# A megakernel's planned instruction order: one aging constant replaced by four and by an addition for each kind of step

## The chip, the cores and the metric

One core of one Trainium2 chip runs the whole program. The metric is the device time of one execution in microseconds; the time before is the median of 3 runs.

## The reference

The input is x, 16 samples of 128 tokens with 256 features, and a context of the same shape. Four layers add to x one after the other, each on a normalised copy:

```
x = x + cross_attention(ctx, layernorm(x))   # 16 heads of 16, causal mask
x = x + block(layernorm(x))                  # self attention with a gate and a scale per head, layernorm,
                                             # router over 8 experts: one expert (256 to 512, norm, gelu, to 256), layernorm
x = x + cross_attention(layernorm(x), ctx)   # rotary positions, causal mask, window of 128
x = x + adapter(layernorm(x))                # 8 of 32 adapters, summed with weights into one 256x256 matrix
```

Everything is float32. The order in which independent samples are computed does not change the result.

## The kernel before

**Steps and engines.** The program is one block with five in-order instruction streams: TensorE ("pe"), ScalarE ("act"), VectorE ("dve"), GpSimd ("pool") and the queue that issues most DMAs ("sp"). The work is cut into steps (engine, name, sample or tile, attention number). A sample's first layer has steps named a_ and b_ (a_T, a_kv, b_o, b_res), its second b_ and c_ (b_v to c_place, c_scatter), the third and fourth d_ and e_ (d_gather, d_scale, d_stat, d_T, d_q with a rotation on VectorE, line 1292, d_bias on GpSimd, line 868, then e_o, e_res, e_ffn, e_out). Each of the three attentions has the same core: `scores` on TensorE (four PSUM banks, called X), `scores` on VectorE (a maximum over 2048 columns, line 1304), `split` on GpSimd, `turn`, `cross` on TensorE (X again), `cross` on ScalarE (the exponentials, line 1157, two instructions) and `mix` on TensorE (line 971). X holds one thing at a time, so the 48 cores follow each other.

**The middle.** The router sorts the tokens by expert: when all 16 samples are routed and scattered to memory (`c_scatter`), 22 tiles of 128 tokens go through the experts, steps t_load, t_rows (transposes, line 881; the copy on ScalarE is line 1209), t_hid (line 1083), t_stat, t_rstd, t_norm, t_hT (line 881), t_gelu (line 1226), t_out (line 1093), t_stat2, t_rstd2, t_norm2, t_store. Then the rows are gathered back (`d_gather`), which needs all 22 tiles stored. The keys and values of the third attention depend on the context alone: steps g_v and g_k (line 889, weights w_kv), g_kT. They are free to run once the second attention's last `mix` is done, as their buffers lie where its exponentials were, and have to be over before the third attention's first exponentials. In the first half `keep_x` stores a sample's x to memory and `a_x` loads the next into its place. The samples 8 to 15 reuse the buffers of samples 0 to 7 in each half.

**The order.** `all_steps()` (line 124 on) lists every step with a cost in microseconds and what it must follow. `plan()` then walks through time with those costs: each of the five engines looks at its steps that have nothing left to wait for, keeps those that could start within 0.1 us (`soon`) of its earliest, and takes the one with the highest rank. The rank is the longest remaining path of costs to the end, less an aging term:

```
rest[key] = cost[key] + max([rest[k] + 0.15 for k in follow[key]] + [0.0])
...
rest = {k: v - age * k[2] for k, v in rest.items()}
```

with k[2] the number of the sample or tile and age 3.0 for all. The walk also hands out the four small PSUM banks (BANK), numbers the cores (NUMBER), and says who empties each bank (EMPTIED). It yields five fixed lists; `build()` writes each engine's stream in that order. On the chip nothing is chosen anew: a step that is late holds up what stands behind it on its engine. DMAs count as landed 2.6 us after their issue in the walk (LOAD).

Of the kernel before, what the change touches and what calls it, by code (L numbers as in the profile page):

```python
# [264 lines left out]
         (("act", "cross"), ("pe", "mix")))  # L265


def plan(s, soon, age, banks=4):

    cost, behind, reader = s.cost, s.behind, s.reader  # L270
    follow = {key: [] for key in cost}
    count = {}
    for key, before in behind.items():
        for k in before:
            follow[k].append(key)
        count[key] = len(before)

    rest, line = {}, [key for key in cost if not count[key]]
    left = dict(count)
    for key in line:  # L280
        for k in follow[key]:
            left[k] -= 1
            if not left[k]:
                line.append(k)
    assert len(line) == len(cost)
    for key in reversed(line):
        rest[key] = cost[key] + max([rest[k] + 0.15 for k in follow[key]] + [0.0])
    rest = {k: v - age * k[2] for k, v in rest.items()}
    left = count
    ready_at = dict(s.begin)  # L290
    free = {"pe": 0.0, "act": 0.0, "dve": 0.0, "pool": 0.0, "sp": 0.0}
    could = {e: [k for k in cost if k[0] == e and not left[k]] for e in free}
    order, ends = {e: [] for e in free}, {}
    number, turn_of = {}, {}
    x_free, x_held = 0.0, None
    bank_free = [0.0] * banks
    held = {}
    bank_of, emptied = {}, {}
    last, last_x = [None] * banks, None
    while any(could.values()):  # L300
        best = None
        for e in free:
            choice = []
            for key in could[e]:
                t = ready_at[key]
                c = (key[2], key[3])
                if key[1] in CORE and key[3] is not None and not (e == "pe" and key[1] == "scores"):
                    if turn_of.get((e, key[1]), 0) != number[c]:
                        continue
                    n = number[c]  # L310
                    for mine, his in PAIRS:
                        if (e, key[1]) == mine and n > 1 and turn_of.get(his, 0) < n - 1:
                            t = None
                    if t is None:
                        continue
                if e == "pe" and key[1] in ("scores", "cross"):
                    if x_held:
                        continue
                    t = max(t, x_free)
                elif e == "pe":  # L320
                    open_ = [f for f in bank_free if f is not None]
                    if not open_:
                        continue
                    t = max(t, min(open_))
                choice.append((max(t, free[e]), key))
            if not choice:
                continue
            first = min(t for t, _ in choice)
            t, key = max((c for c in choice if c[0] <= first + soon), key=lambda c: (rest[c[1]], c[1][1]))
            if best is None or t < best[0]:  # L330
                best = (t, key)
        if best is None:
            return None, 9999.0
        t, key = best
        e, name, b, a = key
        could[e].remove(key)
        end = t + cost[key]
        free[e] = end
        ends[key] = end
        order[e].append((name, b, a))  # L340
        if name == "scores" and e == "pe":
            number[b, a] = len(number)
        if name in CORE and a is not None:
            turn_of[e, name] = turn_of.get((e, name), 0) + 1
        if e == "pe":
            if name in ("scores", "cross"):
                x_held = key
                emptied[key] = last_x
            else:
                i = min((n for n in range(banks) if bank_free[n] is not None), key=lambda n: bank_free[n])  # L350
                bank_free[i] = None
                held[reader[key]] = i
                bank_of[key] = i
                emptied[key] = last[i]
        if (e, name) in (("dve", "scores"), ("act", "cross")):
            x_held, x_free, last_x = None, end + ANY_TO, key
        elif key in held:
            i = held.pop(key)
            bank_free[i], last[i] = end + ANY_TO, key
        for k in follow[key]:  # L360
            lag = LOAD if e == "sp" or name in ("d_gather", "c_scatter") else PE_TO if e == "pe" else ANY_TO
            ready_at[k] = max(ready_at[k], end + (0.03 if k[0] == e and lag != LOAD else lag))
            left[k] -= 1
            if not left[k]:
                could[k[0]].append(k)
    if len(ends) != len(cost):
        return None, 9999.0
    return (order, number, bank_of, emptied, ends), max(ends.values())


(ORDER, NUMBER, BANK, EMPTIED, _), SPAN = plan(all_steps(), 0.1, 3.0)


def numbered(order):
# [1301 lines left out]
```

How the kernel before makes its waits and increments, by code:

```python
def wait(eng, sem, value):  # L57
    if isinstance(value, int) and value <= 0:
        return
    eng.wait_ge(sem, value)
# [17 lines left out]
    def join(self):  # L79
        self.eng.wait_ge(self.sem, self.k)
# [565 lines left out]
            def reach(self, who, n):  # L646
                if self.seen.get(who, 0) < n:
                    self.eng.wait_ge(self.done[who], n)
                    self.seen[who] = n
# [8 lines left out]
            def loaded(self, sem, n):  # L658
                if n and self.seen.get(sem.name, 0) < n:
                    self.eng.wait_ge(sem, n)
                    self.seen[sem.name] = n
# [8 lines left out]
            def kept(u):  # L670
                sp.wait_ge(x_kept[u], 16 * NI)
                sp.wait_ge(cT_kept[u], 16 * NI)
                sp.wait_ge(scattered[u], 16 * NI)
# [1 line left out]
            def step(name, b, a):  # L676
# [9 lines left out]
                    sp.dma_start(cT_keep[b, :, :], cT[u]).then_inc(cT_kept[u], 16)  # L686
                elif name == "keep_x":
                    s.after("pool", "b_bias", b)
                    sp.dma_start(x_keep[b, :, :], xcur[u]).then_inc(x_kept[u], 16)
                elif name == "zero":
                    sp.wait_ge(consts, 1)
                    first, n = b * ZBLOCKS, min(ZBLOCKS, BLOCKS - b * ZBLOCKS)
                    sp.dma_start(sorted_x[first * P:(first + n) * P, :].rearrange("(n p) d -> p n d", p=P),
# [63 lines left out]
                    else:  # L757
                        s.after_all("pe", "t_hid")
                    sp.wait_ge(cT_kept[u], 16 * NI)
                    if b < G_LATE:
```

## Time and profile before

| | us |
|---|---|
| median of 3 runs | 683.42 (682.62 to 684.45) |
| the profiled execution | 685.89 |
| its span, first to last instruction | 684.2 |
| TensorE busy in it | 618.1 |
| VectorE, ScalarE, GpSimd busy | 444.7, 370.3, 267.7 |
| mean granted TensorE clock | 0.968 of 2.4 GHz |

The profiled execution's time is 1.69 us more than its span and 2.47 us above the median. The page's busy times are unions of instruction intervals; what an engine is not busy of a stretch is called idle here. The stages that the windows of the next sections cut out are: start (0 to 17 us), first two attentions (17 to 340), routing and the change to the tiles (340 to 384), tiles (384 to 498), the change to the third attention (498 to 545), third attention and adapter (545 to 672), end (672 to 684.2).

### The profile page before, as it was taken

The numbers are of one execution on the slowest core, as the hardware profiler recorded it, in microseconds if no ns is written. First come the engines' busy times: TensorE is split into PE (matmuls) and PEld (weight loads), VectorE is DVE, ScalarE is ACT, GpSimd is POOL, SyncE is SP. The second block draws the span as 40 slices with busy tenths as digits, with TensorE's granted clock in tenths as the row PEclk, the third lists the DMA queues.
The fourth block names the chain that finished last, engine by engine and source line by source line (L and its number), as shares of the span: only waits on it lengthen the run. The fifth ranks groups of instructions, "written<-read, shape, count | busy, mean of one in ns | idle before, by whom it ended". The sixth has DMA issues, their size and how long they took to land.

```text
span 684.2 us, 20065 instructions
## 1 busy us (share of the span) xinstructions
PE 618.1 (90%) x7944; PEld 471.3 (69%) x7944; DVE 444.7 (65%) x1309; ACT 370.3 (54%) x835; POOL 267.7 (39%) x646
## 2 busy tenths in 40 slices
PE   3999999999899999999978899999937899989996
PEld 3877777888778777788856566665824566766664
DVE  2636665578873555556888588666758766888543
ACT  1655545655446555565521667677762556665443
POOL 5243232222240222211231475666458855443322
PEclk9999999999999999999988999999977799999998
DMA  7998954651210200000115747454031111010000
GB/s 195 316 298 289 305 184 155 199 159 20 70 57 17 73 17 10 17 25 2 43 47 159 231 138 199 132 155 120 29 109 33 34 32 50 27 55 3 17 18 31
DMA packets 63316, 69.60 MB, mean 102 GB/s; under 512 B 10480, under 2 KB 55160, under 8 KB 63224
## 3 DMA queue, kind: packets, MB, share of 16 engines
q1 hardware_dynamic: 60728, 63.81, 30.3%
q0 software_dynamic: 1536, 4.33, 2.0%
q8 instruction: 63, 1.03, 0.6%
q10 hardware_dynamic: 960, 0.20, 0.1%
q14 instruction: 29, 0.24, 0.1%
HBM read 40.83 MB, written 30.47 MB: 104 GB/s over the span
## 4 chain that ended last, share of the span: by engine, by line
PE 72%; ACT 10%; DVE 5%; POOL 4%; issue 4%; DMA 4%; ACTq 1%; POOLq 0%; SPq 0%; DVEq 0%
PE ps L889 18%; PE ps L881 9%; PE ps L896 9%; PE ps L958 8%; PE ps L939 7%; PE ps L971 7%; PE ps L1093 5%; ACT pts L1157 5%; PE ps L1083 4%; PE ps L917 3%; PE ps L954 2%; ACT arenas L1226 2%; DMA x_keep<-arenas 1%; DMA arenas<-in_x 1%; DVE negmax L1304 1%
## 5 line engine op out<-in xcount | busy, mean ns | idle before, releaser
L1304 DVE TENSOR_REDUCE negmax<-ps 128x16 f32<-128x2048 f32 x48 | 109.9, 2290 | 63.9 <-PE ps L939 63.9
L1157 ACT ACTIVATE pts<-ps 128x1024 f32<-128x1024 f32 x96 | 93.1, 1022 | 69.5 <-PE ps L958 69.2
L881 PE MATMUL ps<-ident,arenas 128*128 128x128 f32 x452 | 74.7, 280 | 17.4 <-ACT arenas L1246 11.8
L881 PEld LDWEIGHTS ps<-ident,arenas 128*128 128x128 f32 x452 | 53.7, 143 | 35.6 <-ACT arenas L1246 12.2
L784 POOL TENSOR_TENSOR rstd<-mv,minus_half 128x1 f32<-128x1 f32 x64 | 37.0, 578 | 84.9 <-DVE mv L1270 84.5
L800 POOL CAST parts<-negmax 128x16 bf16<-128x16 f32 x48 | 10.2, 212 | 140.2 <-DVE negmax L1304 140.2
L1093 PE MATMUL ps<-w,arenas 128*128 x176 | 42.8, 387 | 4.0 <-ACT arenas L1226 3.5
L958 PE MATMUL ps<-arenas 32*128 32x128 f32 x960 | 44.4, 302 | 0.0
L954 PE MATMUL ps<-maxT,sel 32*128 32x128 bf16 x768 | 44.3, 218 | 0.0
L1093 PEld LDWEIGHTS ps<-w,arenas 128*128 128x128 f32 x176 | 32.0, 190 | 15.5 <-issue 11.9
L1083 PE MATMUL ps<-w,arenas 128*128 x88 | 41.3, 596 | 0.4 <-DVE arenas L1453 0.2
L1226 ACT ACTIVATE arenas<-ps,arenas 128x128 f32<-128x128 f32 x88 | 33.0, 461 | 14.1 <-PE ps L881 14.0
L958 PEld LDWEIGHTS ps<-arenas 32*128 32x128 f32 x960 | 38.2, 190 | 0.5
L1219 ACT ACTIVATE arenas<-arenas,tile_nmr,tile_rstd 128x512 f32<-128x512 f32 (+1 forms) x44 | 30.6, 716 | 14.1 <-POOL tile_nmr L789 13.7
L889 PE MATMUL ps<-w_kv,pts 128*128 128x256 f32 x128 | 35.5, 412 | 2.5 <-ACT kv L1129 1.6
L1162 ACT COPY arenas<-ps 128x512 f32<-128x512 f32 x30 | 17.6, 587 | 33.4 <-PE ps L971 33.2
L939 PE MATMUL ps<-arenas 32*128 32x256 f32 x480 | 34.7, 403 | 0.5 <-ACT pts L1157 0.5
L784 POOL TENSOR_TENSOR tile_rstd<-tile_mv,minus_half 128x1 f32<-128x1 f32 x44 | 24.8, 564 | 23.5 <-DVE tile_mv L1270 23.5
L1187 ACT COPY arenas<-ps 128x256 f32<-128x256 f32 x60 | 23.0, 385 | 14.6 <-PE ps L881 14.2
L889 PEld LDWEIGHTS ps<-w_kv,pts 128*128 128x128 f32 x128 | 24.0, 202 | 8.1 <-ACT kv L1129 3.4
L1266 DVE BATCH_NORM_STATS2 stats<-arenas 128x6 f32<-128x256 f32 x50 | 21.2, 424 | 10.8 <-DMA arenas<-in_x 10.0
L954 PEld LDWEIGHTS ps<-maxT,sel 32*128 32x128 bf16 x768 | 20.5, 95 | 11.0 <-issue 9.7
(330 smaller groups left out, 1518.6 us busy)
## 6 DMA issues: line engine op xcount, KB each, us to landing
sorted_x<-zeros SPq DMA_DIRECT2D x29, 528.0 KB, 5.9
arenas<-table SPq DMA_DIRECT2D x22, 388.5 KB, 3.3
w<-in_w SPq DMA_DIRECT2D x16, 512.0 KB, 4.9
arenas<-sorted_x SPq DMA_DIRECT2D x22, 132.0 KB, 2.5
sorted_x<-arenas SPq DMA_DIRECT2D x22, 128.0 KB, 2.4
c_in<-in_ctx SPq DMA_DIRECT2D x16, 128.0 KB, 2.9
table<-in_b SPq DMA_DIRECT2D x1, 2048.0 KB
pts<-cT_keep SPq DMA_DIRECT2D x16, 128.0 KB, 2.7
```

Of the source, the lines that this page charges most:

```text
L784: return pool.tensor_tensor(dst[:, :], mv[:, 2:3], minus_half[:, :], ALU.pow)
L881: last = pe.transpose(dst[:, n * P:(n + 1) * P], x, ident[:, :])
L889: last = pe.matmul(dst, xT[:, c * P:(c + 1) * P], w[:, c, :], start=(c == 0), stop=(c == C - 1))
L896: last = pe.matmul(dst[:, n * P:(n + 1) * P], w[:, c, n * P:(n + 1) * P], xT[:, c * P:(c + 1) * P], start=(c == 0), stop=(c == C - 1))
L939: ins = pe.matmul(X[r][:, c * 2 * P:(c + 1) * 2 * P], qT[u][rows, c * P:(c + 1) * P], kexp[u][rows, c, :, :].rearrange("p h k -> p (h k)") ...
L954: pe.matmul(X[r][:, g * P:(g + 1) * P], sel[rows, g, :], maxT[n % 2][rows, :], start=(a == 1), stop=True, skip_group_check=True)
L958: ins = pe.matmul(X[r][:, g * P:(g + 1) * P], kexp[u][rows, c, h, :], qT[u][rows, c * P:(c + 1) * P], start=False, stop=True, skip_group_c ...
L971: ins = pe.matmul(m[VW * j:VW * (j + 1), g * P:(g + 1) * P], v[:, VSTEP * h:VSTEP * h + VW], pts[n % 2][:, (r * 4 + k) * P:(r * 4 + k + 1) ...
L1083: ins = pe.matmul(m, xeT[v][:, c * P:(c + 1) * P], w1[:, c, bass.ds(expert[v] * F, F)], start=(c == 0), stop=(c == C - 1))
L1093: ins = pe.matmul(m[:, 0:D], hT[v][:, c * P:(c + 1) * P], w2_by_e[:, c, bass.ds(expert[v], 1), :].rearrange("p o n -> p (o n)"), start=(c ...
L1157: ins = act.activation(pts[n % 2][:, k * 8 * P:(k + 1) * 8 * P].rearrange("p (a k) -> p a k", a=2), x_all4[:, 2 * k:2 * k + 2, :], ACT.Exp ...
L1304: s.end(dve.tensor_reduce(negmax[n % 2][:, :, :], x_all4.rearrange("p r (g k) -> p r g k", g=4), AX.X, ALU.max, negate=True))
```

## The change

No step, cost or dependence is altered, and no instruction is added or taken away. The rank gets four aging constants, by part of the work (t_ steps 1.25, g_ steps 4.75, third attention and what follows 4.25, the rest 3.0), and an addition for each (engine, name, attention number), from -30 to +46, found by a random climb over the walk. `part_of` tells the part. The walk, run with the new ranks, gives the five lists anew, and with them bank numbers and core numbers.

```diff
--- before.py
+++ after.py
@@ -265,7 +265,47 @@
          (("act", "cross"), ("pe", "mix")))
 
 
-def plan(s, soon, age, banks=4):
+AGE = {"a": 3.0, "t": 1.25, "g": 4.75, "e": 4.25}
+BIAS = {
+    ("act", "a_T", None): 9.0, ("act", "a_cT", None): -8.0, ("act", "a_kv", None): -11.0, ("act", "b_T", None): 14.0, ("act", "b_k", None): 4.0,
+    ("act", "b_oT", None): 15.0, ("act", "b_qT", None): 25.0, ("act", "b_v", None): 6.0, ("act", "c_gate", None): 1.0, ("act", "c_oT", None): -5.0,
+    ("act", "c_x1T", None): 24.0, ("act", "cross", 0): 6.0, ("act", "cross", 1): -12.0, ("act", "cross", 2): 21.0, ("act", "d_T", None): -14.0,
+    ("act", "d_kx", None): 10.0, ("act", "d_norm", None): 10.0, ("act", "d_qT", None): 6.0, ("act", "e_T", None): 22.0,
+    ("act", "e_norm", None): -13.0, ("act", "e_oT", None): 2.0, ("act", "g_kT", None): 5.0, ("act", "g_v", None): -21.0, ("act", "mix", 1): -15.0,
+    ("act", "mix", 2): -26.0, ("act", "t_gelu", None): -4.0, ("act", "t_norm", None): -6.0, ("act", "t_norm2", None): -12.0,
+    ("act", "t_rows", None): 46.0, ("act", "t_weigh", None): -24.0, ("act", "turn", 0): 3.0, ("act", "turn", 1): 1.0, ("act", "turn", 2): 11.0,
+    ("dve", "a_norm", None): 1.0, ("dve", "a_q", None): 8.0, ("dve", "a_stat", None): 3.0, ("dve", "b_norm", None): -3.0, ("dve", "b_o", None): 6.0,
+    ("dve", "b_q", None): 23.0, ("dve", "b_res", None): -4.0, ("dve", "b_stat", None): -15.0, ("dve", "c_o", None): 6.0, ("dve", "c_out", None): 9.0,
+    ("dve", "c_stat", None): 1.0, ("dve", "c_sum", None): 2.0, ("dve", "d_q", None): 3.0, ("dve", "d_stat", None): -18.0,
+    ("dve", "e_ffn", None): 17.0, ("dve", "e_o", None): 5.0, ("dve", "e_res", None): 19.0, ("dve", "e_stat", None): -16.0, ("dve", "g_k", None): 4.0,
+    ("dve", "ids", None): -16.0, ("dve", "m_add", None): 5.0, ("dve", "m_row", None): 16.0, ("dve", "r_count", None): 11.0,
+    ("dve", "scores", 0): 20.0, ("dve", "scores", 1): 3.0, ("dve", "scores", 2): 43.0, ("dve", "t_hid", None): -18.0, ("dve", "t_out", None): 4.0,
+    ("dve", "t_stat", None): 8.0, ("dve", "t_stat2", None): 29.0, ("dve", "w_fold", None): 14.0, ("dve", "w_fold3", None): -1.0,
+    ("dve", "z_fold", None): -6.0, ("pe", "a_cT", None): 4.0, ("pe", "a_q", None): 1.0, ("pe", "b_T", None): 43.0, ("pe", "b_o", None): -1.0,
+    ("pe", "b_qT", None): -1.0, ("pe", "c_logits", None): 4.0, ("pe", "c_o", None): 2.0, ("pe", "c_oT", None): 26.0, ("pe", "c_out", None): 2.0,
+    ("pe", "c_place", None): -12.0, ("pe", "c_x1T", None): -1.0, ("pe", "cross", 0): -1.0, ("pe", "cross", 1): 1.0, ("pe", "cross", 2): 22.0,
+    ("pe", "d_T", None): -1.0, ("pe", "d_q", None): -10.0, ("pe", "d_qT", None): 6.0, ("pe", "e_T", None): -1.0, ("pe", "e_ffn", None): 12.0,
+    ("pe", "e_oT", None): 2.0, ("pe", "e_res", None): -1.0, ("pe", "g_k", None): -1.0, ("pe", "g_kT", None): 1.0, ("pe", "m_row", None): -4.0,
+    ("pe", "mix", 1): -1.0, ("pe", "mix", 2): 1.0, ("pe", "r_count", None): -14.0, ("pe", "scores", 0): -2.0, ("pe", "scores", 1): -1.0,
+    ("pe", "scores", 2): 18.0, ("pe", "t_hid", None): -2.0, ("pe", "t_rows", None): 8.0, ("pe", "turn", 0): 7.0, ("pe", "turn", 2): 1.0,
+    ("pe", "w_fold", None): -2.0, ("pe", "w_fold3", None): 13.0, ("pool", "a_bias", None): -1.0, ("pool", "a_rstd", None): -12.0,
+    ("pool", "b_bias", None): -13.0, ("pool", "b_rstd", None): -11.0, ("pool", "c_rstd", None): 1.0, ("pool", "c_scatter", None): -29.0,
+    ("pool", "d_bias", None): 5.0, ("pool", "d_gather", None): -30.0, ("pool", "d_rstd", None): -1.0, ("pool", "d_scale", None): -6.0,
+    ("pool", "e_bias", None): 3.0, ("pool", "e_rstd", None): -3.0, ("pool", "g_one", None): 21.0, ("pool", "split", 0): 7.0,
+    ("pool", "split", 1): 1.0, ("pool", "split", 2): 15.0, ("pool", "t_bias", None): 5.0, ("pool", "t_rstd", None): 20.0,
+    ("pool", "t_rstd2", None): 4.0, ("sp", "a_c", None): -5.0, ("sp", "a_x", None): -1.0, ("sp", "d_x", None): 1.0, ("sp", "e_out", None): 20.0,
+    ("sp", "g_c", None): 28.0, ("sp", "keep_c", None): 37.0, ("sp", "keep_x", None): -22.0, ("sp", "m_load", None): -1.0, ("sp", "r_o3", None): -4.0,
+    ("sp", "rows", None): -13.0, ("sp", "t_load", None): -7.0, ("sp", "table", None): 34.0, ("sp", "w_down", None): 3.0, ("sp", "w_kv3", None): 29.0,
+    ("sp", "w_o3", None): 2.0, ("sp", "w_q3", None): -25.0, ("sp", "w_up", None): -10.0, ("sp", "zero", None): 8.0,
+}
+
+
+def part_of(key):
+
+    return "t" if key[1][:2] == "t_" else "g" if key[1][:2] == "g_" else "e" if key[3] == 2 or key[1][:2] in ("d_", "e_") else "a"
+
+
+def plan(s, soon, banks=4):
 
     cost, behind, reader = s.cost, s.behind, s.reader
     follow = {key: [] for key in cost}
@@ -285,7 +325,7 @@
     assert len(line) == len(cost)
     for key in reversed(line):
         rest[key] = cost[key] + max([rest[k] + 0.15 for k in follow[key]] + [0.0])
-    rest = {k: v - age * k[2] for k, v in rest.items()}
+    rest = {k: v - AGE[part_of(k)] * k[2] + BIAS.get((k[0], k[1], k[3]), 0.0) for k, v in rest.items()}
     left = count
     ready_at = dict(s.begin)
     free = {"pe": 0.0, "act": 0.0, "dve": 0.0, "pool": 0.0, "sp": 0.0}
@@ -368,7 +408,7 @@
     return (order, number, bank_of, emptied, ends), max(ends.values())
 
 
-(ORDER, NUMBER, BANK, EMPTIED, _), SPAN = plan(all_steps(), 0.1, 3.0)
+(ORDER, NUMBER, BANK, EMPTIED, _), SPAN = plan(all_steps(), 0.1)
 
 
 def numbered(order):
```

## Rows read from the trace of the kernel before

**Rows 1.** The page, part 1: busy time, share of the span, instructions.
```profile
PE 618.1 (90%) x7944; PEld 471.3 (69%) x7944; DVE 444.7 (65%) x1309; ACT 370.3 (54%) x835; POOL 267.7 (39%) x646
```

**Rows 2.** Windows by stage: length, then busy (count) per engine, clock, DMA, GB/s.
```profile
0.00:17.00 17.00, 6.64 (x27) 5.09 (x28) 4.05 (x21) 2.98 (x7) 9.87 (x47) 1.00 0.72 195
17.00:340.00 323.00, 314.58 (x4827) 253.60 (x4826) 199.48 (x555) 177.04 (x413) 86.43 (x235) 0.99 0.37 118
340.00:384.00 44.00, 35.34 (x168) 26.21 (x167) 36.52 (x161) 10.33 (x33) 10.48 (x23) 0.88 0.42 131
384.00:498.00 114.00, 108.64 (x466) 75.38 (x467) 81.12 (x261) 80.75 (x187) 67.39 (x148) 1.00 0.46 137
498.00:545.00 47.00, 28.67 (x319) 18.85 (x321) 32.76 (x81) 22.75 (x47) 36.34 (x61) 0.75 0.20 58
545.00:672.00 127.00, 117.07 (x2125) 87.87 (x2119) 86.70 (x220) 73.84 (x145) 53.86 (x128) 1.00 0.09 28
672.00:684.20 12.20, 7.17 (x27) 4.32 (x25) 4.04 (x14) 2.59 (x6) 3.33 (x7) 0.76 0.13 43
```

**Rows 3.** Waits of TensorE over the span: total us, times, longest.
```profile
PE ps L881 <- ACT arenas L1246: 11.8, 2, 10.5
PE ps L917 <- ACT pts L1157: 9.7, 13, 1.7
...
PE ps L1093 <- ACT arenas L1226: 3.5, 7, 1.3
```

**Rows 4.** TensorE's timeline, last tiles and the gap: start, us, line, count [idle before].
```profile
485.24 1.89 PE L889 MATMUL ps<-w_kv,pts 128*128 128x256 f32 x8
...
488.91 0.60 PE L881 MATMUL ps<-ident,arenas 128*128 128x128 f32 x4
489.35 1.89 PE L889 MATMUL ps<-w_kv,pts 128*128 128x256 f32 x8
...
493.03 0.60 PE L881 MATMUL ps<-ident,arenas 128*128 128x128 f32 x4
...
495.41 1.89 PE L1093 MATMUL ps<-w,arenas 128*128 x8
...
511.97 0.66 PE L881 MATMUL ps<-ident,arenas 128*128 128x128 f32 x2 [10.47 <-ACT arenas L1246]
```

**Rows 5.** TensorE's timeline after the gap: one projection at either clock.
```profile
513.09 2.07 PE L889 MATMUL ps<-w_q,arenas 128*128 128x256 f32 x4 [0.46 <-ACT arenas L1184]
...
519.05 1.03 PE L889 MATMUL ps<-w_q,arenas 128*128 128x256 f32 x4
```

**Rows 6.** ScalarE's timeline, the exponentials of four cores of the third attention.
```profile
577.85 1.94 ACT L1157 ACTIVATE pts<-ps 128x1024 f32<-128x1024 f32 x2 [1.47 <-PE ps L958]
...
585.96 1.94 ACT L1157 ACTIVATE pts<-ps 128x1024 f32<-128x1024 f32 x2 [1.27 <-PE ps L958]
...
590.11 1.94 ACT L1157 ACTIVATE pts<-ps 128x1024 f32<-128x1024 f32 x2 [0.52 <-PE ps L958]
...
612.66 1.94 ACT L1157 ACTIVATE pts<-ps 128x1024 f32<-128x1024 f32 x2 [1.91 <-PE ps L958]
```

**Rows 7.** Lines 868 and 1292: shortest, median, longest ns of one.
```profile
L868 POOL TENSOR_TENSOR arenas<-arenas,r_o x10: 717/792/947, 522.2 to 604.3; 128x256 f32<-128x256 f32 x10
...
L1292 DVE TENSOR_TENSOR arenas<-arenas,rope x10: 424/426/887, 516.2 to 614.5; 128x256 f32<-128x256 f32 x10
```

**Rows 8.** Groups of instructions: busy us, mean ns of one, idle before.
```profile
L1304 DVE TENSOR_REDUCE negmax<-ps 128x16 f32<-128x2048 f32 x48 | 109.9, 2290 | 63.9 <-PE ps L939 63.9
L1157 ACT ACTIVATE pts<-ps 128x1024 f32<-128x1024 f32 x96 | 93.1, 1022 | 69.5 <-PE ps L958 69.2
...
L1209 ACT COPY arenas<-ps 128x256 f32<-128x256 f32 x22 | 8.2, 377 | 6.0 <-PE ps L881 6.0
```

**Rows 9.** The chain of waits, a reload of x: start, us, what.
```profile
65.25 4.75 DMA x_keep<-arenas
70.01 4.34 DMA arenas<-in_x
```

## The prediction

> **What bounds the kernel now.** I began with the page's busy times [rows 1]: TensorE is busy for 618.1 of 684.2 us, and no other engine for more than 65%. The change adds and removes no instruction, so it can only move the 66.1 us in which TensorE is idle, and whatever its matmuls cost above their full-clock time. The windows by stage [rows 2] show where these lie; idle is the length less TensorE's busy time: start 10.4, first two attentions 8.4 of 323, change to the tiles 8.7 of 44, tiles 5.4 of 114, change to the third attention 18.3 of 47, third attention 9.9 of 127, end 5.0. The first two attentions are 97% full; what is to be had lies mostly behind 340 us. The granted clock falls in the same two changes, to 0.88 and 0.75 on average. Then I read TensorE's waits [rows 3]: one wait of 10.5 us makes most of the idle time at 500 us, 13 waits for the exponentials make 9.7, and 7 for the experts' gelu 3.5.
>
> Does the walk describe this chip? Its costs agree with the groups [rows 8]: it has 2.32 us for VectorE's maximum, the trace 2.29; 2.1 for a core's exponentials, the trace two of 1.02; and 0.39 for the copy of t_rows, the trace 0.38. It knows nothing of the clock, and a DMA lands after 2.6 us in it, where the reload of x took 4.75 and 4.34 [rows 9]. So an order that is better in the walk should mostly be better here, with a loss where the chip departs from it.
>
> **The change part by part.** Ranks decide only between steps that could start within 0.1 us of each other. I took the old lists and compared both rankings at every choice. TensorE has 764 steps, 698 were taken from several, and 351 of these would now go another way; of ScalarE's 590 steps 60, of VectorE's 518 45, of GpSimd's 322 11, of the DMA queue's 216 11. The edit acts mostly on TensorE. Five terms:
>
> *Last tiles.* The old ranks put the leftover key and value work in between: g_v of sample 12 had rank 9 and t_out of tile 21 rank 5. Now they have -12 and 42, as the tiles age by 1.25 instead of 3 and the g_ steps by 4.75. In the trace [rows 4] two projections of 1.89 us together stand at 485.24, ahead of the transposes of the last tile but one (488.91), and another two at 489.35, ahead of those of the last tile (493.03); its t_out starts at 495.41. It ends at 497.30, the leftovers behind it at 501.50, and TensorE stands idle for 10.47 us until 511.97, since the third attention waits for the last tile's store. Those two pairs stand in the last tile's way for up to 3.8 us; behind t_out they would fill the gap at no cost. I take -3.5, as the ranks leave no doubt and both pairs are in its way. Bounds: -3.8, and 0 where the last tile is late for another reason. Late next is its normalisation, store and gather, which no rank shortens.
>
> *Restart.* Of the 18.3 idle us 10.5 are that gap; 7.9 follow it. Matmuls are slow there: a projection took 2.07 us at 513.09 and 1.03 at 519.05 [rows 5], so 1.2 and 2.4 GHz. The new ranks lift the core (VectorE's scores by 43, TensorE's cross by 22, split by 15), and put d_bias ahead of d_gather or d_scale in 8 of GpSimd's choices, though d_bias is needed only much later. One costs 0.73 to 0.79 us [rows 7]. Bounds: -7.9 (all idle time goes) and +6.3 (8 x 0.79 all on the path). GpSimd is busy for 36.3 of 47 us here, which speaks for little gain; I take -1.5.
>
> *Change to the tiles.* 8.7 us idle and a lower clock, while VectorE is busy for 36.5 of 44 us with the last samples' normalisation and routing: it leads there. The new order puts w_fold3 (one projection, 1.03) and c_sum, c_o ahead. Bounds: -8.7 and +1.0. Few of VectorE's choices change (18 from 320 to 360 us of the walk), and its work stays. I take -2.0.
>
> *Third attention.* X holds one core at a time, and exponentials follow each other every 8.11 us (577.85, 585.96) [rows 6]. After 590.11 the next come at 612.66: 22.55 us, 14.4 more than a beat, of which 4.0 come back as the core before came 4.15 after its forerunner; 10.4 us of X are lost while samples 8 to 15 wait for the buffers of 0 to 7. The new ranks lift what frees them (e_ffn by 12 on TensorE and 17 on VectorE, e_res by 19, e_T by 22), but lower e_norm (-13), e_stat (-16) and what fills them (d_q -10, d_stat -18, d_gather -30). TensorE does other work in that break, and has only 9.9 us idle in the stage, so that bounds the gain: -9.9. The loss is bounded by the 10.4 us of a second such break. I take -2.0, as the additions pull both ways.
>
> *First two attentions, tiles apart from their end, start and end.* 8.4 us idle in 323 and 5.4 in 114, at full clock: 0, hidden by TensorE's own queue. If the cover goes, the price is a late x: 4.75 and 4.34 are 3.9 us over two landings of 2.6, and keep_x loses 22. Bounds: -8.4 and +3.9 for the first, -5.4 and +8.3 (below) for the second. Start (constants) and end (the last sample's chain) have an order that dependences give: 0.
>
> Sum: -3.5 - 1.5 - 2.0 - 2.0 = -9.0. Against the profiled execution, span 684.2 becomes 675.2, and with 1.69 around it 676.9; this execution lies 2.47 above the median, so 674.4 for the median of 683.42. About 0.3% (2.1 us) is what a measurement here can tell from no change.
>
> **The rivals.**
> *ScalarE holds back the tiles (slower).* Its t_rows gains 46 (tile 21 now has 97, t_gelu of tile 0 has 120, of tile 10 only 71). In the old lists 22 of its choices would now take a t_rows ahead of a t_norm, t_norm2 or t_gelu. TensorE already waits 7 times for the gelu [rows 3]. Each costs 0.377 us [rows 8]: 8.3 us if all fall on the path, and the gain at the last tiles goes too. With the other stages kept at -4.0 (restart at 0): 683.4 + 8.3 - 4.0 = 687.7. It decides once over a third of them delay a gelu for which TensorE waits. Against it: ScalarE is busy for 81 of 114 us, so most land in its idle time, and an early t_rows gives TensorE its next t_hid. 14%.
>
> *Nothing to tell.* The orders swap within slack, and what the walk gains is lost where its DMA and GpSimd times are short: 683.4. For it: 97% fullness before 340 us. 11%.
>
> *The walk's gain arrives in full.* Half of the idle time of each stage that ranks can touch: 3.9 + 4.3 + 5.0 + 4.2 and the 3.8 of the last tiles are 21.2, so 662.2. For it: the good costs; against it: the same engine choices decide 18 idle us of which 10 are one chain. 12%.
>
> *GpSimd and VectorE collide.* Line 1292 takes 426 ns and at times 887, line 868 717 and at times 947 [rows 7]: they hold each other up. If the 8 early d_bias meet the rotations in the restart, each adds 0.46 to VectorE: 3.7, so 678.1. 8%. The Trainium skill, SBUF — State Buffer, section SBUF: two separate sides, says that a VectorE instruction with two SBUF inputs and a GpSimd one that reads SBUF lock each other out for the whole instruction, whoever starts first. By that rule, the trace agrees in kind: the longest rotation step is a short one plus less than one d_bias.
>
> **How the numbers follow.** The forecast, a part of each gain, has 55% (its own range 668 to 681). Faster by over 0.3%: 0.55 + 0.12 + 0.08 = 0.75; within: 0.11; slower: 0.14. The range goes from 663, just above the full gain, to 685, which leaves most of the slower case out and little else.
>
> **What the new profile would show.** Right: the last t_out comes 3 us earlier against the stage's start, with more projections behind it, and a gap under 7.5 us; TensorE's idle total falls from 66 to about 57; its busy time stays at 618 but for the clock. Right for the third attention: the longest pause between exponentials is under 22.5 us. Wrong: more waits for line 1226 than 3.5 us, or d_bias ahead of the first d_scale. The forecast fails if the idle time only changes its stage, or if reloads of x come to stop TensorE before 340 us.

## The result and the profile after

The changed kernel takes 656.78 us (median of 4 runs, 655.39 to 659.66) against 683.64 (4 runs): a ratio of 0.9613 with a 95% interval of 0.9575 to 0.9652. That is 26.9 us, three times the 9.0 us of the forecast, and below its range. The profiled execution has a span of 656.1 us and a mean granted clock of 0.979.

The page's busy times, which answer to [rows 1]:

```profile
PE 609.0 (93%) x7944; PEld 471.8 (72%) x7944; DVE 445.5 (68%) x1309; ACT 370.5 (56%) x835; POOL 269.8 (41%) x646
```

TensorE's busy time fell from 618.1 to 609.0 and its idle time (span less busy time) from 66.1 to 47.1. To see where, I cut both traces at the same events instead of the same times: the first t_hid, the end of the last t_out, the first d_q, the first and the last exponentials of the third attention, the end. Windows of the kernel before (length, then busy time and count of TensorE, its weight loads, VectorE, ScalarE, GpSimd; clock; DMA share; GB/s):

```profile
17.00:380.40 363.40, 347.08 (x4984) 278.46 (x4983) 232.77 (x709) 185.87 (x441) 94.97 (x253) 0.98 0.37 118
380.40:497.30 116.90, 110.78 (x474) 76.13 (x474) 83.73 (x265) 82.24 (x191) 69.34 (x152) 1.00 0.47 139
497.30:513.09 15.79, 3.88 (x19) 2.59 (x17) 7.52 (x26) 10.85 (x24) 9.67 (x14) 0.72 0.39 118
513.09:535.38 22.29, 17.55 (x167) 11.42 (x168) 19.42 (x44) 6.62 (x15) 18.20 (x30) 0.74 0.12 31
535.38:668.84 133.46, 121.90 (x2211) 90.60 (x2210) 91.53 (x226) 77.44 (x152) 61.05 (x142) 0.99 0.10 29
668.84:684.20 15.36, 10.28 (x70) 7.03 (x70) 5.66 (x21) 4.27 (x11) 4.61 (x9) 0.81 0.10 34
```

The same windows of the changed kernel:

```profile
17.00:371.70 354.70, 345.40 (x4993) 282.45 (x4992) 234.29 (x714) 186.58 (x443) 95.23 (x253) 0.98 0.39 122
371.70:473.16 101.46, 100.22 (x433) 68.28 (x432) 75.12 (x241) 80.14 (x182) 70.03 (x151) 1.00 0.52 157
473.16:491.56 18.40, 11.32 (x54) 8.72 (x52) 15.61 (x46) 13.32 (x32) 11.38 (x18) 0.93 0.38 118
491.56:508.70 17.14, 12.74 (x159) 8.74 (x159) 15.68 (x36) 5.38 (x12) 15.30 (x25) 0.88 0.14 36
508.70:640.35 131.65, 123.41 (x2217) 92.02 (x2217) 95.08 (x234) 77.96 (x154) 63.35 (x146) 1.00 0.10 29
640.35:656.10 15.75, 9.28 (x70) 6.57 (x70) 5.59 (x21) 4.27 (x10) 4.61 (x9) 0.89 0.10 34
```

The lengths change by -8.7 (17 us to the first t_hid), -15.4 (tiles), +2.6 (to the first d_q), -5.2 (to the first exponentials), -1.8 (third attention) and +0.4 (end): -28.1. The tiles are the largest part. TensorE has 433 matmuls in them instead of 474, and idles for 1.2 us instead of 6.1. The work that left them stands mostly right behind, where it had been idle. The projections of the keys and values alone (line 889, in the changed kernel line 929), in the tiles before and after:

```profile
380.40:497.30 116.90, 15.22 (x62) 10.96 (x62) 1.00 0.47 139
371.70:473.16 101.46, 7.37 (x29) 4.92 (x29) 1.00 0.52 157
```

So 7.9 of the 15.4 us are projections that left the tiles, 4.9 are idle time that went, and the rest is other work that left with them. Behind the tiles stand 40 of these matmuls instead of 12. The changed kernel's TensorE timeline there:

```profile
462.82 1.89 PE L1133 MATMUL ps<-w,arenas 128*128 x8
...
469.32 3.84 PE L1133 MATMUL ps<-w,arenas 128*128 x16
472.99 0.38 PE L921 MATMUL ps<-ident,pts 128*128 128x128 f32 x2
473.21 3.62 PE L929 MATMUL ps<-w_kv,pts 128*128 128x256 f32 x16
...
487.36 0.44 PE L921 MATMUL ps<-ident,pts 128*128 128x128 f32 x2 [2.90 <-DVE pts L1334]
490.44 0.66 PE L921 MATMUL ps<-ident,arenas 128*128 128x128 f32 x2 [2.64 <-ACT arenas L1286]
```

Up to 472.99 us the last tiles' products follow each other with nothing between but their transposes (in [rows 4] two key and value projections stood between each pair). From 473.21 the projections of the keys and values (w_kv) fill what was the gap, and the one wait of 10.47 us has become one of 2.90 and one of 2.64 with work between. The waits say the same; rows of TensorE's waits, which answer to [rows 3]:

```profile
PE ps L957 <- ACT pts L1197: 4.9, 8, 1.3
...
PE ps L921 <- DVE pts L1334: 3.2, 2, 2.9
PE ps L921 <- ACT arenas L1286: 2.6, 1, 2.6
...
PE ps L1133 <- ACT arenas L1266: 0.6, 1, 0.6
```

The wait for the gelu fell from 3.5 us to 0.6. That for the exponentials fell from 9.7 to 4.9, while at the same line the waits for VectorE's maximum rose from 2.1 to 4.4. As the filler runs on, the granted clock keeps 0.93 and 0.88 in the two windows after the tiles, where it had 0.72 and 0.74. If the clock has only its two levels, the mean of 0.968 means 2 x 0.032 x 684.2 = 44 us at 1.2 GHz before, and 0.979 means 28 us after. Work of 16 us at the lower level takes 8 at the higher, so the clock can account for most of the 9.1 us of busy time (an estimate, for a TensorE that works through them).

### The profile page after: what moved, and what is told of

It reads as the page before. It is cut to its first block, busy times and chain, and to the rows that moved or that the text cites. A ratio compares the mean times of both kernels' runs of the same rounds, so it can differ in the third digit from the quotient of the medians.

```text
span 656.1 us, 20093 instructions
## 1 busy us (share of the span) xinstructions
PE 609.0 (93%) x7944; PEld 471.8 (72%) x7944; DVE 445.5 (68%) x1309; ACT 370.5 (56%) x835; POOL 269.8 (41%) x646
## 4 chain that ended last, share of the span: by engine, by line
PE 78%; ACT 8%; DVE 6%; issue 2%; POOL 2%; DMA 2%; ACTq 1%; SPq 0%; POOLq 0%
PE ps L929 20%; PE ps L921 10%; PE ps L936 9%; PE ps L998 8%; PE ps L979 7%; PE ps L1011 6%; PE ps L1133 6%; PE ps L1123 5%; ACT pts L1197 4%; PE ps L957 3%; PE ps L994 2%; DVE negmax L1344 2%; DMA x_keep<-arenas 1%; POOL rstd L824 1%; DMA arenas<-in_x 1%
## 5 line engine op out<-in xcount | busy, mean ns | idle before, releaser
L921 PE MATMUL ps<-ident,arenas 128*128 128x128 f32 x452 | 77.3, 281 | 3.7 <-ACT arenas L1286 2.6
L921 PEld LDWEIGHTS ps<-ident,arenas 128*128 128x128 f32 x452 | 53.6, 142 | 27.5 <-issue 16.3
L824 POOL TENSOR_TENSOR tile_rstd<-tile_mv,minus_half 128x1 f32<-128x1 f32 x44 | 26.6, 605 | 17.3 <-DVE tile_mv L1310 17.2
L1202 ACT COPY arenas<-ps 128x512 f32<-128x512 f32 x30 | 17.6, 587 | 22.6 <-PE ps L1011 22.4
L1227 ACT COPY arenas<-ps 128x256 f32<-128x256 f32 x60 | 22.2, 378 | 10.1 <-PE ps L921 10.1
```

What stands on the lines that cost most here:

```text
L824: return pool.tensor_tensor(dst[:, :], mv[:, 2:3], minus_half[:, :], ALU.pow)
L921: last = pe.transpose(dst[:, n * P:(n + 1) * P], x, ident[:, :])
```

## The experiments

I ran twelve kernels. Each changes only AGE and BIAS in the changed kernel's file; with AGE at 3.0 throughout and BIAS empty the lists are those of the kernel before. The theories at the start: **walk** (what the planner's walk gains, the chip gains), **leftovers** (my forecast's: key and value steps get out of the last tiles' way), **chance** (differences of a few us in the walk are lost on the chip). In the table the walk's ratio is the end of its walk over that of the kernel before (673.2 in its own units), the measured one comes with its interval. A ratio is taken against executions of the kernel before from the same round: their medians were 683.64 us for the change, 686.55 for e1 to e4, 685.18 for e5 to e8 and 688.59 for e9 to e12, so times of different rounds are compared by ratio.

| kernel | walk | measured | interval |
|---|---|---|---|
| the change | 0.966 | 0.9613 | 0.9575 to 0.9652 |
| e1_t_age | 0.985 | 0.9834 | 0.9752 to 0.9916 |
| e2_g_last | 0.996 | 0.9934 | 0.9905 to 0.9963 |
| e3_first_half | 0.990 | 0.9856 | 0.9783 to 0.9929 |
| e4_third_att | 0.993 | 0.995 | 0.9912 to 0.9988 |
| e5_no_cross | 1.003 | 1.0101 | 1.0058 to 1.0144 |
| e6_g_first | 0.974 | 0.9732 | 0.9706 to 0.9759 |
| e7_t_age_4 | 1.007 | 1.0126 | 1.0086 to 1.0166 |
| e8_climb | 0.955 | 0.964 | 0.9604 to 0.9676 |
| e9_feed | 0.995 | 0.9956 | 0.9921 to 0.9991 |
| e10_drain | 0.991 | 0.9876 | 0.9804 to 0.9947 |
| e11_mix | 0.959 | 0.9619 | 0.9557 to 0.968 |
| e12_climb_b | 0.957 | 0.9555 | 0.9495 to 0.9615 |

The walk's ratio lies in the interval for nine of the thirteen, and is off by at most 0.009 (e8_climb). Where a difference is smaller than its interval, the table does not decide.

**e1_t_age.** One number.

```diff
-AGE = {"a": 3.0, "t": 3.0, "g": 3.0, "e": 3.0}
+AGE = {"a": 3.0, "t": 1.25, "g": 3.0, "e": 3.0}
 BIAS = {}
```

> Old ranks with one number changed: tiles age by 1.25 instead of 3.0, no additions. Walk theory (what the planner's walk gains, the chip gains): its walk ends 10.3 earlier than that of before, all of it in the tile stage, so about 673, with the stretch from the first t_hid to the last t_out down from 116.7 to about 106. Leftover theory (the tiles gain because key and value steps are ranked behind them; my forecast's term): tiles are lifted over most g_ steps here too, by up to 37, but only what stands in the last tile's way counts, so -3.5: 680. Chance theory (a rank change below some 10 us in the walk is lost in the chip's own timing): 683 plus or minus 3.

Measured: 674.77 us, ratio 0.9834. Its windows of the tiles and to the first d_q:

```profile
377.90:483.09 105.19, 102.94 (x444) 70.97 (x444) 78.68 (x250) 81.14 (x184) 69.91 (x151) 1.00 0.53 154
483.09:500.42 17.33, 10.04 (x49) 7.83 (x48) 14.69 (x41) 12.84 (x30) 9.78 (x16) 0.93 0.38 112
```

The tiles take 105.2 us instead of 116.9: one number of the 143 gives 11.7 us where all of them give 15.4, and leaves 49 matmuls for the gap instead of 19. Of the 11.7 us, 5.8 are key and value projections that left the tiles (38 of their matmuls there instead of 62, 9.4 us instead of 15.2) and 3.9 are idle time. TensorE's timeline in the middle of the tiles, e1_t_age (L1093 is t_hid, L1103 t_out there):

```profile
421.20 3.60 PE L1093 MATMUL ps<-w,arenas 128*128 x8
...
425.57 3.69 PE L1093 MATMUL ps<-w,arenas 128*128 x8
...
437.74 1.89 PE L1103 MATMUL ps<-w,arenas 128*128 x8
439.47 0.60 PE L891 MATMUL ps<-ident,arenas 128*128 128x128 f32 x4
439.91 1.89 PE L1103 MATMUL ps<-w,arenas 128*128 x8
```

and of the kernel before (L1083 t_hid, L1093 t_out):

```profile
437.36 1.99 PE L1093 MATMUL ps<-w,arenas 128*128 x8
439.19 1.88 PE L1083 MATMUL ps<-w,arenas 128*128 x4
440.90 1.89 PE L1093 MATMUL ps<-w,arenas 128*128 x8
...
445.00 1.03 PE L889 MATMUL ps<-w_kv,pts 128*128 128x256 f32 x4
```

Before, t_out and t_hid take turns, and a key or value projection (445.00) steps in when no tile is ready: the t_out behind it, at 446.77, still waits 0.30 us for its gelu. With the smaller aging TensorE makes four t_hid close together (421.20 and 425.57, two tiles each), takes turns twice (not shown), and from 437.74 to 448 makes five t_out with nothing but transposes between.

**e2_g_last.** The leftovers alone.

```diff
-BIAS = {}
+BIAS = {(g_v, g_k, g_kT on pe, act, dve): -40.0}
```

> Old ranks, only the key and value steps g_v, g_k, g_kT lowered by 40 on all engines. Leftover theory: most of the tile stage's 15 us comes back, at least the 3.5 us of the forecast; 668 to 680. Walk theory: the walk gains 3.0, so 680, and the tile stage stays at about 113 us, because the filler was taken only where no tile step was ready. Chance theory: 683 plus or minus 3.

Measured: 680.7, ratio 0.9934. The windows of the tiles and of the time to the first d_q:

```profile
378.30:492.68 114.38, 108.52 (x463) 73.96 (x462) 81.52 (x260) 80.91 (x188) 70.04 (x152) 1.00 0.49 145
492.68:509.07 16.39, 6.09 (x32) 4.63 (x29) 10.00 (x32) 11.73 (x27) 9.55 (x14) 0.81 0.38 110
```

The tiles get 2.5 us shorter. My term of -3.5 was a fair size for what it described, but what it described is a small part of the tiles' gain. With the old order of the tiles the leftovers theory falls: a key or value step was mostly taken because no tile step was ready, and ranking it lower does not make one ready. The walk of the kernel before has 23 such steps on TensorE among the tiles, and at 17 of them no tile step could have started; with the -40 it still has 19.

**e3_first_half and e4_third_att.** The additions (and for e4 the aging) of one part of the work each.

```diff
-BIAS = {}
+BIAS = {the additions for a_, b_, c_ and cores 0 and 1}        # e3
+BIAS = {the additions for d_, e_ and core 2}; AGE["e"] = 4.25  # e4
```

> New additions only for the steps of the first two attentions (a_, b_, c_ and their cores); all aging 3.0. Walk theory: the walk gains 6.8 (7.5 at the last mix of the second attention), so 675 to 676, and the stretch from 17 us to that mix falls from 322 by about 8 to 11. Forecast theory (nothing to be had where TensorE is 97 percent busy): 683, or at most a few us less. If TensorE's busy time in that stretch also falls by about 6 with the same instructions, busy time holds hidden stalls.

> New aging (4.25) and additions only for the third attention and the adapter. Walk theory: the walk gains 4.6, so 678. Forecast theory: -2.0 to -3.5, 680 to 681.5. Chance theory: 683 plus or minus 3. If all three parts (tiles, first half, third attention) add up to more than 20 of the 26.9 us, the stages gain separately.

Measured: 677.64 (0.9856) and 684.63 (0.995). Windows of e3_first_half: 17 us to the last mix of the second attention, and on to the first t_hid.

```profile
17.00:327.13 310.13, 307.10 (x4811) 251.24 (x4810) 197.64 (x553) 176.47 (x411) 86.09 (x234) 1.00 0.39 123
327.13:373.10 45.97, 38.93 (x174) 30.11 (x173) 35.05 (x157) 9.44 (x30) 9.11 (x19) 0.74 0.37 115
```

The first t_hid is at 373.1 instead of 380.4: 7.3 us from a stage that I had called full (by single executions, of which the last section has the spread). The last mix of the second attention comes at 327.1 instead of 339.2; 4.8 of these 12 us go back before the tiles, at a granted clock of 0.74. The walk had 7.5 units for that mix. TensorE's busy time up to it falls by 6.7 us at a count of 4811 instead of 4821, but up to the first t_hid only by 1.1, so most of it is work that moved behind the mix and not a stall hidden in busy time. Windows of e4_third_att: from the last mix to the first t_hid, and the restart.

```profile
338.46:383.30 44.84, 35.88 (x164) 27.52 (x165) 34.11 (x156) 9.57 (x30) 8.70 (x19) 0.81 0.35 111
516.01:535.53 19.52, 14.36 (x160) 9.81 (x160) 18.23 (x42) 5.52 (x13) 15.17 (x26) 0.76 0.14 36
```

The restart takes 19.5 us instead of 22.3; the third attention itself 133.8 against 133.5 (at a clock of 0.97 against 0.99), so this trace shows no gain there from its own additions. The ratios of e1, e3 and e4 multiply to 0.9644, against 0.9613 of the whole. That fits stages that gain nearly separately, though the intervals leave the product uncertain by about 0.01.

**e5_no_cross.** The changed kernel without one addition.

```diff
-    ("pe", "cross", 2): 22.0,
```

> The changed kernel without one addition, TensorE's cross of the third attention (+22). Its scores keep +18 and so outrank it: five to seven cores run their scores before the first cross, and X is held by one kind after the other. Walk theory: the walk ends 24.8 later than that of the changed kernel (675.1 against 650.3), nearly all of it after the last tile, so about 681 to 683 here, the first exponentials about 19 later against the first d_q. Chance theory, and my forecast's view that the additions only pull both ways for a few us: 657 to 665.

Measured: 691.08, ratio 1.0101: slower than before the change, and 33 us behind the changed kernel by the ratios (0.049 of 683.6), where the walk had 24.8. Windows of the restart and the third attention:

```profile
491.20:533.42 42.22, 28.58 (x316) 18.01 (x316) 33.27 (x66) 9.75 (x24) 34.02 (x64) 0.78 0.12 33
533.42:674.31 140.89, 119.23 (x2060) 87.06 (x2060) 77.07 (x202) 74.54 (x143) 43.72 (x106) 0.95 0.07 22
```

The stages up to the first d_q (491.2) are as in the changed kernel; then the first exponentials take 42.2 us to come instead of 17.1, and the stage behind them 140.9 instead of 131.7. scores alone keeps its +18, overtakes cross and takes X: in TensorE's list six cores now have their scores ahead of the first cross, instead of two. Kernels with neither addition, as the one before, take 22 us here. So the values are no list of small gains: this one balances another. The third attention's clock of 0.95 instead of 1.00 may hold some of what the walk did not foresee; no run separates it.

**e6_g_first.** The changed kernel with all g_v, g_k and g_kT raised by 40.

```diff
-    ("pe", "g_k", None): -1.0, ("dve", "g_k", None): 4.0, ...
+    ("pe", "g_k", None): 39.0, ("dve", "g_k", None): 44.0, ...
```

> The changed kernel with g_v, g_k, g_kT raised by 40 on every engine, so that key and value steps compete with the tiles again. Leftover theory: the gap of 10 us opens again and the tile stage grows by up to 10: 668 to 672. Walk theory: the walk ends 5.5 later, 6.5 of it in the tiles, so 662 to 664.

Measured: 665.96, ratio 0.9732. Windows of the tiles and to the first d_q:

```profile
372.90:481.41 108.51, 104.90 (x453) 71.89 (x452) 79.81 (x255) 81.53 (x185) 71.17 (x151) 1.00 0.51 150
481.41:497.48 16.07, 5.03 (x26) 3.69 (x23) 9.06 (x31) 11.64 (x26) 10.15 (x17) 0.75 0.41 121
```

In the changed kernel's surroundings the filler's rank is worth 7.1 us in the tiles (108.5 against 101.5), of which 2.3 come back in a shorter gap, and TensorE waits 9.46 us there in one piece again. So the leftovers are worth little in the old order and more in the new one. The time is above the 662 to 664 of the walk theory and below the 668 to 672 of the other; the walk's ratio of 0.974 is met. From the first d_q on, TensorE's list differs from the changed kernel's in three steps, yet the restart takes 19.2 us at a clock of 0.76 instead of 17.1 at 0.88.

**e7_t_age_4.** The other way.

```diff
-AGE["t"] = 3.0
+AGE["t"] = 4.0
```

> Old ranks, tiles age by 4.0 instead of 3.0, no additions: the opposite way from the change. Walk theory: the walk ends 4.4 later than that of before, so 0.5 to 1.5 percent slower than before (687 to 693), the stretch of the tiles 121 instead of 117, as the oldest tile is drained before new ones are fed. Chance theory: within 3 us of before on either side.

Measured: 693.75, ratio 1.0126. Windows of the tiles and to the first d_q:

```profile
380.50:503.42 122.92, 115.88 (x489) 77.30 (x488) 86.88 (x270) 83.48 (x194) 70.52 (x151) 1.00 0.46 132
503.42:519.71 16.29, 0.70 (x3) 0.29 (x2) 6.30 (x21) 10.19 (x21) 9.83 (x16) 0.63 0.38 114
```

The tiles take 122.9 us, and TensorE is busy for 0.7 of the 16.3 us behind them: no filler is left, and the clock falls to 0.63. Chance does not explain this: the walk had the sign of a slower kernel and about half of its size (0.7% against 1.3%), and 4.5 of the tiles' 6.0 us.

**e9_feed and e10_drain.** Is it that new tiles are fed ahead of older ones' output products?

```diff
-BIAS = {}
+BIAS = {(pe, t_rows), (pe, t_hid), (sp, t_load): +10}   # e9, AGE["t"] = 3.0
+BIAS = {(pe, t_out), (pe, t_hT): +20}                   # e10, AGE["t"] = 1.25
```

> Old ranks and aging; only t_rows and t_hid on TensorE and t_load raised by 10, so that new tiles are fed ahead of older ones' output products: t_hid is on average 2.5 tiles ahead of t_out, as with tile aging 1.25 alone (2.4; before 1.9). Feeding theory (tile aging 1.25 helps because new tiles are fed first): the tile stretch falls to about 105, as in e1_t_age, so 0.983 to 0.985 of before. Walk theory (only the whole order counts, and no single trait of it): the walk gains 3.7, so 0.993 to 0.996 and a tile stretch of about 113.

> Tiles age by 1.25 as in e1_t_age, but t_out and t_hT are raised by 20 on TensorE, so that the output products of loaded tiles go first and t_hid leads by only 1.5 tiles. Feeding theory: nothing is left of the gain, 0.997 to 1.01. Walk theory: the walk gains 6.1, so 0.989 to 0.992, the tile stretch about 111.

Measured: 0.9956 and 0.9876. The tiles' window of e9_feed, then that of e10_drain:

```profile
380.10:492.66 112.56, 109.38 (x474) 76.40 (x474) 83.45 (x265) 82.93 (x191) 70.55 (x152) 1.00 0.51 145
```

```profile
379.70:490.53 110.83, 106.90 (x454) 72.49 (x454) 81.61 (x255) 80.83 (x186) 70.09 (x151) 1.00 0.53 147
```

e9_feed has the lead of t_hid over t_out that e1_t_age has, and 4.3 of its 11.7 us; e10_drain has less lead than the kernel before, and keeps 6.1. Feeding first is a part of it at best. The walk foresaw both (0.995, 0.991; tiles of 113.0 and 110.5). One trait goes with the rest: in e9_feed as many key and value projections stay in the tiles as before (62 matmuls), in e10_drain 46, in e1_t_age 38. What in the order under aging 1.25 lets them leave I could not isolate.

**e8_climb, e11_mix, e12_climb_b.** Climbing on.

```diff
-BIAS = {the change's}
+BIAS = {40 minutes further along the same random climb}                 # e8; e12 with other draws
+BIAS = {e8's for a_, b_, c_, t_, g_; the change's for d_, e_, core 2}   # e11
+AGE = {a: 3.0; t, g, e: 1.75, 5.0, 5.0 in e8; 1.75, 5.0, 4.25 in e11; 0.5, 4.5, 4.25 in e12}
```

> A further random climb of 40 minutes over the same walk, begun from the changed kernel's numbers; all steps and costs as they are. Its walk ends at 643.2, 7.1 before that of the changed kernel. Walk theory: 648 to 651 here (a ratio of about 0.989 to the changed kernel). If climbing further only fits the walk's errors: 654 to 660, no better than the changed kernel.

> The further climbed numbers of e8_climb for the first two attentions, the tiles and the key and value steps, the changed kernel's for the third attention. Its walk ends at 645.4, 4.9 before that of the changed kernel. e8_climb lost against its walk in the restart and the third attention (stretches of 19.5, 19.2 and 133.4 where the changed kernel has 18.4, 17.1 and 131.7). If that loss lies in the order of the third attention: 0.956 to 0.960 of before. If the loss comes from the clock and the early end of the fillers, whatever the order: 0.961 to 0.965.

> A second climb over the same walk with other random draws, begun from the changed kernel's numbers, walk's end 644.4 (changed kernel 650.3). Walk theory: 0.955 to 0.958 of before. If e8_climb's loss against the walk is what further climbing gives in general: 0.960 to 0.966, again no better than the changed kernel.

Measured: 0.964, 0.9619 and 0.9555, where the change has 0.9613; all intervals overlap with the change's. The walk had promised 7.1, 4.9 and 5.9 units more. e8_climb lies outside what the walk asked; e12_climb_b lies inside (0.955 to 0.958), and for e11_mix and e12_climb_b the interval covers both ranges, so these two decide nothing. e8_climb's windows to the first d_q and the restart:

```profile
471.07:490.54 19.47, 12.93 (x61) 9.80 (x59) 17.54 (x50) 14.41 (x34) 12.33 (x18) 0.86 0.40 119
490.54:509.72 19.18, 14.43 (x159) 9.43 (x159) 15.38 (x29) 5.11 (x11) 14.65 (x24) 0.78 0.13 37
```

Its two windows take 38.7 us against 35.5 in the changed kernel, at a clock of 0.86 and 0.78 instead of 0.93 and 0.88. The walk knows no clock; that this is where e8_climb loses its gain is argued from these windows and not tested by itself. e11_mix has the restart in 17.9 us and 0.88 again, but loses it in the third attention (133.6) and before the tiles (a clock of 0.77 there). e12_climb_b is the lowest ratio of all, and no version is shown to beat the changed kernel.

## Why the prediction was wrong

- **What bounds the kernel:** right. Both kernels run the same instructions, and most of the gain (19.0 of 28.1 us of span) is idle time of TensorE; the other 9.1 us are busy time, which the forecast left at 618 "but for the clock".
- **The walk as a guide:** right in words, and then not used. The forecast said that what is better in the walk should mostly be better here, but sized its terms by single waits in the old trace. Their sum of 9.0 had no part in which many small exchanges add up. The walk's own end, 650.3 units instead of 673.2, would have given 660.2 us.
- **Last tiles, -3.5 with a bound of -3.8:** this step failed. It followed the last tile back over two projections and took that for the whole. The stage gave 15.4, or 12.8 with the 2.6 by which the time behind it grew. The rest of the stage was put at 0, "hidden by TensorE's own queue", with a bound of -5.4, its idle time. That bound was wrong in kind: e1_t_age shows that key and value work can leave the stage for the gap behind it, so the stage can shrink by more than it idles. A fairer bound for stage and gap together is the idle time of both, 6.1 + 11.9 = 18.0 us by the windows above, and the term that was mis-sized by most is this one: 11.7 us from one aging constant.
- **First two attentions and change to the tiles, 0 and -2.0:** -8.7 measured, -7.3 by e3_first_half alone. 97% fullness was read as nothing to be had; of the 8.4 us of idle time up to the last mix e3_first_half keeps 3.0, and of the 16.3 up to the first t_hid 10.1.
- **Restart, -1.5 with a bound of -7.9:** gap and restart together went from 38.1 to 35.5 us although 35 more matmuls run in the gap; -5.2 for the restart alone. The bound by idle time was wrong in kind here too: TensorE idles for 4.7 us in the restart before and 4.4 after, and what fell is its busy time, from 17.6 to 12.7 us, with 8 matmuls fewer and at a clock of 0.88 instead of 0.74. e4_third_att has 2.8 of the 5.2 at a clock of 0.76. The other 2.4 go with the clock, as e6_g_first suggests (19.2 us at 0.76 with nearly the same list). The forecast gave the clock no price of its own.
- **Third attention, -2.0:** -1.8, and that is luck. Six runs have the old lists for the third attention and what follows (e1, e2, e3, e7, e9, e10), and it took them 131.3 to 135.4 us; e4_third_att, e11_mix and e6_g_first have nearly the new ones and took 133.8, 133.6 and 131.9. So no run shows that this order gained 1.8 us. Weighing the additions one by one by their sign misled, as e5_no_cross shows. The order did do one thing that was forecast: the break between exponentials that I had measured at 22.55 us is split in two. ScalarE's timeline of the changed kernel:

```profile
566.30 1.91 ACT L1197 ACTIVATE pts<-ps 128x1024 f32<-128x1024 f32 x2
...
581.51 1.94 ACT L1197 ACTIVATE pts<-ps 128x1024 f32<-128x1024 f32 x2 [0.81 <-PE ps L998]
...
587.21 1.91 ACT L1197 ACTIVATE pts<-ps 128x1024 f32<-128x1024 f32 x2
...
599.79 1.94 ACT L1197 ACTIVATE pts<-ps 128x1024 f32<-128x1024 f32 x2 [1.47 <-PE ps L998]
```

  The longest pause is now 15.2 us (566.30 to 581.51), and another of 12.6 follows.
- **The signs.** The forecast's signs of being right all came (a shorter gap, less idle time, a pause under 22.5 us) and its signs of being wrong did not, although its sum was a third of the gain: they told the direction and not the size.
- **The rivals.** ScalarE holding back the tiles: it did not, the wait for the gelu fell to 0.6 us. Nothing to tell: no. The walk's gain in full (12%, 662.2): nearest, and still 5 us above the median; it was worked out from half of each stage's idle time, with the tiles bounded as above, and not from the walk. GpSimd and VectorE colliding: d_bias did move ahead of gathers, though not of the first d_scale, and the rotations were not hit. Line 1292 is line 1332 in the changed kernel (shortest, median and longest ns, first and last start). What was hit is the instruction behind a rotation, line 1334:

```profile
L1332 DVE TENSOR_TENSOR arenas<-arenas,rope x10: 424/425/426, 494.7 to 598.5; 128x256 f32<-128x256 f32 x10
...
494.66 0.42 DVE L1332 TENSOR_TENSOR arenas<-arenas,rope 128x256 f32<-128x256 f32 x1
495.12 0.83 DVE L1334 TENSOR_TENSOR arenas<-arenas,w 128x256 f32<-128x256 f32 x1
...
494.72 2.51 POOL L908 TENSOR_TENSOR arenas<-arenas,r_o 128x256 f32<-128x256 f32 x3
```

  The rotation began 0.06 us before GpSimd's three additions (d_bias) and kept its 0.42 us. The additions took 2.51 us, where three alone take about 3 x 0.72, and the next instruction on VectorE took 0.83 instead of 0.42. By the section SBUF: two separate sides of the Trainium skill's page SBUF — State Buffer, the one of two such instructions that starts first has the shared port for its whole length and the other is blocked. The trace agrees with that here. The early d_bias did not make this worse than it was: in the restart before, three of VectorE's instructions in a row (520.78 to 523.4 us) took over 0.8 us each.

## What to carry to other kernels

Where a change is a new answer of a planner, compare its model with the trace stage by stage; if they agree to a few per cent, the model's own gain is a better forecast than any walk along single waits, and the idle time of one stage is no bound where filler can move to the next. That rests on thirteen orders of one program. A busy share of 97% still leaves idle time that an order can win, and work that may run anywhere belongs into the longest gap. Once the model's gain per step is below its own errors (here perhaps the clock behind a gap), climb no further without measuring.

## What the runs showed of the hardware

- The same instruction order took 377.9, 380.4 and 383.3 us to the first t_hid in the profiled executions of e1_t_age, the kernel before and e4_third_att, whose lists are the same up to there (e7_t_age_4, e9_feed and e10_drain, with the same lists, took 379.7 to 380.5). In the window before the tiles the granted clock was 0.92, 0.88 and 0.81. Of the 5.4 us, 3.9 arose in that window between e1_t_age and e4_third_att (41.0 and 44.8 us), but e1_t_age and the kernel before took 41.0 and 41.2 there at different clocks, so the clock is not shown to be the cause of all of it. A stage of a single execution is thus open to some 5 us of luck, and the differences by stage above carry it.
- The clock fell behind the tiles with how little TensorE did there: busy for 0.7 of 16.3 us, 0.63 (e7_t_age_4); for 3.9 of 15.8, 0.72 (before); for 6.1 of 16.4, 0.81 (e2_g_last); for 11.3 of 18.4, 0.93 (the change). It is not the busy time alone: e8_climb was busy for 12.9 of 19.5 us there and had 0.86.
